# Whole turns as integers, one instruction for both squares, and norms of four items on 16 rows, in a two-layer recurrent block

### What is the reference?

```python
z = x @ W_in                                   # then a causal convolution of 4 taps, + b_conv
x_val = z[..., :D].reshape(B, L, 32, 32)
x_gate = silu(z[..., D:2*D])
p = exp(clip(score_scale * s_raw, -20, 20))
phi = x_val[..., None] * theta                 # 4 angles per value
poly = w[0] + w[1]*x5 - w[2]*x5**2
cs = cumsum(p*time_w * [poly*cos(phi), poly*sin(phi), 1], axis=1)
re, im = cs_re / den, cs_im / den
mean_sq = (sum(re**2) + sum(im**2)) / 256      # per head, over 32 channels x 4 angles
rsq = rsqrt(mean_sq + 1e-5)
y = (re * rsq * n_re) @ W_re + (im * rsq * n_im) @ W_im
out = (y * x_gate) @ W_out
```

### What does the change do?

Four things are changed. ScalarE writes the angle in turns as a 32-bit integer, which rounds it, and VectorE's subtraction reads that integer; the instruction that took the magic constant away is gone. The two sums of a step lie side by side in one tile, so one ScalarE instruction squares both and one GpSimd instruction copies both carries. The squares of four items are summed into 16 rows of PM, one row per head; Ln and Exp run once per four items on these 16 rows, and matmuls spread each item's rows back to 128 for VectorE, which multiplies y a second time; the first product is PY with the gate alone. The output rows of the first half start four steps later, and their normalization, turn and load move one step on and to the next row's place, so that of row 6 comes after the last step.

```diff
@@ -79,10 +79,18 @@
     c["c_kexp"] = kex.reshape(64, 8 * 128)
-    bo = np.zeros((128, 128), BF16NP)
-    for r in range(128):
-        bo[r, (r // 32) * 32:(r // 32) * 32 + 32] = 1
-    c["c_bones"] = bo
+    sel = np.zeros((128, 96), BF16NP)
+    spread = np.zeros((16, 4, 128), BF16NP)
+    for i in range(4):
+        for r in range(128):
+            sel[r, i * 16 + i * 4 + r // 32] = 1
+            spread[i * 4 + r // 32, i, r] = 1
+    for g in range(2):
+        for j in range(16):
+            sel[16 * g + j, 64 + g * 16 + j] = 1
+            sel[32 + 16 * g + j, 64 + g * 16 + j] = 1
+    c["c_msel"] = sel
+    c["c_rexp"] = spread.reshape(16, 512)
     return c
@@ -765,8 +773,14 @@
 
-    j, q = divmod(s - 35, 4)
+    j, q = divmod(s - 39, 4)
     return (j, q) if 0 <= j < 7 else (None, None)
+
+
+def spread_norms(s):
+
+    g, q = divmod(s - 19, 16)
+    return (4 * g + 2 * q, 4 * g + 2 * q + 1) if 0 <= g < 3 and q < 2 else ()
 
@@ -779,10 +793,12 @@
             users.append(("bc", it + 1))
+        users += [("rs", i) for i in spread_norms(s)]
         j, q = out_step(s)
...
     users.append(("out", 7))
+    users += [("rs", i) for i in range(12, 16)]
     return {u: n % 2 for n, u in enumerate(users)}
@@ -846,11 +862,13 @@
             load_x(0)
+        if q == 0 and j > 0:
+            turn(j - 1)
+            load_x(j)
         if q == 0:
             store(j)
-        if q == 2:
-            turn(j)
-            load_x(j + 1)
+    turn(6)
+    load_x(7)
     store(7)
@@ -894,11 +912,10 @@
         if s < 32:
-            for r in range(2):
-                ci = 2 * s + r
-                gp.wait_ge(S[f"v_scan{r}"], s + 1)
-                gp.tensor_copy(m["carr"][:, ci:ci + 1],
-                               m[f"cs{r}{s % 2}"][:, W - 1:W]).then_inc(S["g_carry"], 1)
+            gp.wait_ge(S["v_scan1"], s + 1)
+            gp.tensor_copy(m["carr"][:, 2 * s:2 * s + 2],
+                           bass.AP(m[f"cs{s % 2}"], W - 1, [[2 * W, 128], [W, 2]])).then_inc(
+                               S["g_carry"], 1)
         if kind is not None:
@@ -956,32 +973,43 @@
         it, mm = divmod(s, 4)
-        h, c = divmod(it, 8)
+        g, i = divmod(it, 4)
         k = s % 2
-        if mm == 0:
-            if it > 0:
-                te.wait_ge(S["a_lm"], it)
+        if s % 16 == 0:
+            if g > 0:
+                te.wait_ge(S["a_lm"], g)
             for x in range(2):
-                a = h * W + x * 512
-                te.matmul(PM[:, x * 512:(x + 1) * 512], m["kexp"][:, c * 128:(c + 1) * 128],
+                a = g // 2 * W + x * 512
+                te.matmul(PM[0:16, x * 512:(x + 1) * 512],
+                          m["msel"][0:64, 64 + g % 2 * 16:80 + g % 2 * 16],
                           m["d2"][:, a:a + 512], start=True, stop=False)
...
             for x in range(2):
-                ins = te.matmul(PM[:, x * 512:(x + 1) * 512], m["bones"][:],
-                                m[f"sq{r}{k}"][:, x * 512:(x + 1) * 512], start=False,
-                                stop=(mm == 3 and r == 1))
-        if mm == 3:
+                ins = te.matmul(PM[0:16, x * 512:(x + 1) * 512],
+                                m["msel"][:, i * 16:(i + 1) * 16],
+                                m[f"sq{k}"][:, r * W + x * 512:r * W + (x + 1) * 512],
+                                start=False, stop=(s % 16 == 15 and r == 1))
+        if s % 16 == 15:
             ins.then_inc(S["p_msq"], 1)
         if mm == 0 and it > 0:
-            te.wait_ge(S["v_y"], it)
+            te.wait_ge(S["v_y0"], it)
         for r in range(2):
...
                                 m["wyb"][:, (r * 4 + mm) * 128:(r * 4 + mm + 1) * 128],
-                                m[f"cs{r}{k}"][:, x * 512:(x + 1) * 512],
+                                m[f"cs{k}"][:, r * W + x * 512:r * W + (x + 1) * 512],
                                 start=(mm == 0 and r == 0), stop=(mm == 3 and r == 1))
         ins.then_inc(S["p_y"], 1)
+
+    def spread_norm(it):
+        P = take("rs", it, "v_y", it + 1)
+        te.wait_ge(S["a_rn"], it // 4 + 1)
+        for x in range(2):
+            ins = te.matmul(P[:, x * 512:(x + 1) * 512],
+                            m["rexp"][:, it % 4 * 128:(it % 4 + 1) * 128],
+                            m["rn"][:, x * 512:(x + 1) * 512], start=True, stop=True)
+        ins.then_inc(S["p_rs"], 1)
 
@@ -1011,13 +1039,17 @@
             spread(it + 1)
+        for i in spread_norms(s):
+            spread_norm(i)
         j, q = out_step(s)
...
     project_out(7, take("out", 7, "v_mul", 8))
-    places = [(PS[:, 0:1024], held[0]), (PS[:, 1024:2048], held[1]), (PY, (S["v_y"], 16)),
-              (PM, (S["a_lm"], 16))]
+    for i in range(12, 16):
+        spread_norm(i)
+    places = [(PS[:, 0:1024], held[0]), (PS[:, 1024:2048], held[1]), (PY, (S["v_y0"], 16)),
+              (PM, (S["a_lm"], 4))]
     for i in range(8, 16):
@@ -1046,20 +1078,14 @@
 
-    def turns(s):
-        v.wait_ge(S["a_u"], s + 1)
-        f = m[f"frac{s % 2}"][:]
-        step.up(v.tensor_scalar(out=f, in0=f, scalar1=MAGIC, scalar2=None,
-                                op0=ALU.subtract))
-        return step.n
-
-    def rest(s, turned):
+    def rest(s):
         it, mm = divmod(s, 4)
...
         f = m[f"frac{s % 2}"][:]
-        v.wait_ge(step.sem, turned)
-        v.scalar_tensor_tensor(out=f, in0=m[f"xv{it % 2}"][:], scalar=thd[:, th:th + 1], in1=f,
-                               op0=ALU.mult, op1=ALU.subtract).then_inc(S["v_frac"], 1)
+        v.wait_ge(S["a_u"], s + 1)
+        v.scalar_tensor_tensor(out=f, in0=m[f"xv{it % 2}"][:], scalar=thd[:, th:th + 1],
+                               in1=f.bitcast(I32), op0=ALU.mult,
+                               op1=ALU.subtract).then_inc(S["v_frac"], 1)
 
@@ -1080,23 +1106,23 @@
             if s < 34:
-                v.wait_ge(S["g_carry"], 2 * s - 2)
-        v.tensor_tensor_scan(m[f"cs{r}{s % 2}"][:], vr[:], vr[:], init, ALU.add,
+                v.wait_ge(S["g_carry"], s - 1)
+        v.tensor_tensor_scan(m[f"cs{s % 2}"][:, r * W:(r + 1) * W], vr[:], vr[:], init, ALU.add,
                              ALU.bypass).then_inc(S[f"v_scan{r}"], 1)
 
-    def finish_y(it):
+    def gated(it):
         h, c = divmod(it, 8)
-        gr = m["gr"]
-        v.wait_ge(S["a_rn"], it + 1)
-        if it > 0:
-            v.wait_ge(S["v_y"], it)
-        v.tensor_tensor(gr[:], m[f"gate{it % 2}"][:], m["rn"][:], ALU.mult).then_inc(
-            S["v_gr"], 1)
-        v.wait_ge(S["v_gr"], it + 1)
         v.wait_ge(S["p_y"], 4 * it + 4)
...
             v.wait_ge(S[f"d_tp{(c - 2) % 4}"], 16 * ((c - 2) // 4 + 1))
-        v.tensor_tensor(y_of(K, h, c), PY, gr[:], ALU.mult).then_inc(S["v_y"], 1)
+        v.tensor_tensor(y_of(K, h, c), PY, m[f"gate{it % 2}"][:], ALU.mult).then_inc(
+            S["v_y0"], 1)
+
+    def normed(it):
+        y = y_of(K, it // 8, it % 8)
+        v.wait_ge(S["v_y0"], it + 1)
+        v.wait_ge(S["p_rs"], it + 1)
+        v.tensor_tensor(y, ring_ps(K, "rs", it), y, ALU.mult).then_inc(S["v_y"], 1)
 
@@ -1134,31 +1160,34 @@
     poly(0)
-    rest(0, turns(0))
+    rest(0)
     for s in range(NS):
         it, mm = divmod(s, 4)
-        more = s + 1 < NS
+        j, q = out_step(s)
         values(s, 0)
-        if more:
-            turned = turns(s + 1)
         values(s, 1)
-        if more:
-            rest(s + 1, turned)
+        if s + 1 < NS:
+            rest(s + 1)
         scan(s, 0)
         if mm == 1 and it > 0:
-            finish_y(it - 1)
+            gated(it - 1)
         scan(s, 1)
...
             poly(it + 1)
-        j, q = out_step(s)
+        for i in spread_norms(s):
+            normed(i)
         if q == 0:
+            if j > 0:
+                normalize(j - 1)
             gate_out(j, ring_ps(K, "out", j))
...
             moments(j)
-        if q == 2:
-            normalize(j)
+    gated(NI - 1)
+    moments(6)
+    normalize(6)
     gate_out(7, ring_ps(K, "out", 7))
-    finish_y(NI - 1)
+    for i in range(12, 16):
+        normed(i)
     for i in range(8, 18):
@@ -1196,7 +1224,7 @@
             if it >= 2:
-                a.wait_ge(S["v_gr"], it - 1)
+                a.wait_ge(S["v_y0"], it - 1)
             a.activation(m[f"gate{b}"][:], ring_ps(K, "cv", n), AF.Silu, bias=bias,
@@ -1207,9 +1235,8 @@
             a.wait_ge(S["a_abs"], s - 1)
-        a.activation(m[f"frac{s % 2}"][:], m[f"xv{it % 2}"][:], AF.Identity,
-                     bias=m["magic"][:, 0:1], scale=m["thd"][:, th:th + 1]).then_inc(
-                         S["a_u"], 1)
+        a.activation(m[f"frac{s % 2}"][:].bitcast(I32), m[f"xv{it % 2}"][:], AF.Identity,
+                     bias=0.0, scale=m["thd"][:, th:th + 1]).then_inc(S["a_u"], 1)
 
@@ -1232,20 +1259,20 @@
             a.wait_ge(S["p_y"], s - 1)
-        for r in range(2):
-            ins = a.activation(m[f"sq{r}{k}"][:], m[f"cs{r}{k}"][:], AF.Square, bias=0.0,
-                               scale=1.0)
```

(61 more changed lines are left out.)

### What did one profiled run look like?

How to read it: one execution, slowest core, us unless ns; L and a number is a source line. 1 busy time by engine, 2 the same in 40 slices (tenths; PEclk the granted TensorE clock), 3 DMA queues, 4 the chain that set the end, 5 groups by cost and what they waited for, 6 DMA issues and landing times.

```text
span 2293.9 us, 24959 instructions; the slowest of 8 cores (2283.0 to 2293.9 us)
## 1 busy us (share of the span) xinstructions
PE 1631.1 (71%) x7314; PEld 650.7 (28%) x7445; DVE 1362.8 (59%) x1789; ACT 1248.1 (54%) x1441; POOL 175.9 (8%) x244
## 2 busy tenths in 40 slices
PE   0066457666666664669999987897387888876786
PEld 0022122222222221234444433233263222321222
DVE  8788589999988888644331026236564434342654
ACT  1474288989878877521111123123254777777783
POOL 1000032333100000000000000000020000000000
PEclk9987777787866777779999999899558999998998
DMA  6453311010131311454541031001121000002233
GB/s 165 107 113 60 51 23 28 14 28 14 28 65 37 61 34 32 113 139 74 92 74 28 1 47 22 5 10 23 18 47 33 10 15 10 15 6 46 74 100 112
DMA packets 103707, 113.34 MB, mean 49 GB/s; under 512 B 80148, under 2 KB 80564, under 8 KB 101496
## 3 DMA queue, kind: packets, MB, share of 16 engines
q1 hardware_dynamic: 91192, 71.05, 12.4%
q0 software_dynamic: 12384, 40.69, 11.2%
HBM read 115.96 MB, written 16.81 MB: 58 GB/s over the span
## 4 chain that ended last, share of the span: by engine, by line
PE 42%; DVE 22%; ACT 17%; issue 15%; DMA 2%; DVEq 1%; ACTq 0%; SPq 0%; POOL 0%; POOLq 0%; another core or an unknown queue 0%
PE PS L1384 10%; PE PS L1400 5%; DVE cs L1084 4%; PE PS L2005 3%; PE PS L2052 3%; PE PS L2027 3%; PE PS L1607 3%; PE PS L992 3%; PE PS L929 2%; ACT wgu L2257 2%; DVE rt L1630 2%; ACT pt L2257 2%; PE PS L941 2%; ACT sqr L1693 1%; DVE frac L1061 1%
## 5 line engine op out<-in xcount | busy, mean ns | idle before, releaser
L1384 PE MATMUL PS<-xn_fm,wgu 128*128 128x512 bf16 x1003 | 221.1, 380 | 1.3 <-issue 0.2
L971 PE MATMUL PS<-sq,bones 128*128 128x512 bf16 x254 | 94.6, 511 | 123.8 <-ACT sq L1236 123.3
L929 PE MATMUL PS<-xn_fm,wz 128*128 128x512 bf16 x499 | 131.3, 418 | 27.8 <-SPq L2310 24.7
L1084 DVE TENSOR_TENSOR_SCAN cs<-vr,carr 128x1024 bf16<-128x1024 bf16 x64 | 147.5, 2336 | 0.0
L2257 ACT ACTIVATE wgu<-PS,negb 128x1024 bf16<-128x1024 f32 (+2 forms) x128 | 122.4, 986 | 44.6 <-PE PS L2027 44.5
L1084 DVE TENSOR_TENSOR_SCAN cs<-vr 128x1024 bf16<-128x1024 bf16 x64 | 143.5, 2274 | 0.0
L2257 ACT ACTIVATE pt<-PS,negb 128x1024 bf16<-128x1024 f32 (+2 forms) x128 | 121.4, 978 | 38.2 <-PE PS L2027 38.2
L1480 ACT ACTIVATE rl<-PS 128x1024 bf16<-128x1024 f32 x32 | 32.8, 1025 | 199.0 <-PE PS L1384 199.0
L1384 PEld LDWEIGHTS PS<-xn_fm,wgu 128*128 128x128 bf16 x1024 | 100.5, 98 | 121.6 <-issue 1.8
L2005 PE MATMUL PS<-RQ,wgu 128*128 128x512 bf16 x500 | 127.2, 397 | 9.3 <-DVE RV L2201 8.4
L1236 ACT ACTIVATE sq<-cs 128x1024 bf16<-128x1024 bf16 x128 | 127.7, 1045 | 5.4 <-DVE cs L1084 4.9
(11 more groups left out here) (303 smaller groups left out, 3285.2 us busy)
## 6 DMA issues: line engine op xcount, KB each, us to landing
wz<-l_wz POOLq DMA_DIRECT2D x32, 384.0 KB, 5.3
xt<-x SPq DMA_DIRECT2D x8, 1024.0 KB, 7.0
wgu<-l_wgu POOLq DMA_DIRECT2D x8, 1024.0 KB, 11.7
wgu<-l_wproj POOLq DMA_DIRECT2D x32, 256.0 KB, 3.9
RQ<-x SPq DMA_DIRECT2D x16, 512.0 KB, 5.0
out<-RQ SPq DMA_DIRECT2D x16, 512.0 KB, 3.7
xres<-x SPq DMA_DIRECT2D x10, 512.0 KB, 4.7
x<-sgt SPq DMA_DIRECT2D x10, 512.0 KB, 2.6
```

The source lines that it names most:

```text
L929: ins = te.matmul(P[:, s * 512:(s + 1) * 512], wz[:, dc * 128:(dc + 1) * 128], m["xn_fm"][:, a:a + 512], start=(dc == 0), stop=(dc == 7))
L971: ins = te.matmul(PM[:, x * 512:(x + 1) * 512], m["bones"][:], m[f"sq{r}{k}"][:, x * 512:(x + 1) * 512], start=False, stop=(mm == 3 and r ...
L1084: v.tensor_tensor_scan(m[f"cs{r}{s % 2}"][:], vr[:], vr[:], init, ALU.add, ALU.bypass).then_inc(S[f"v_scan{r}"], 1)
L1384: ins = te.matmul(PS[:, bb + f * 512:bb + (f + 1) * 512], w[:, dc * 512 + f * 128:dc * 512 + (f + 1) * 128], X[:, dc * T + tt * 512:dc * T ...
```

### How fast was the old version?

| | |
|---|---|
| time, median of 3 runs | 2295.74 us (2293.0 to 2408.2) |
| time of the profiled execution | 2295.98 us |
| its span in the profile (slowest core) | 2293.9 us |
| spans of the 8 cores | 2283.0 to 2293.9 us |
| busy: TensorE, VectorE, ScalarE, GpSimd | 71%, 59%, 54%, 8% |
| the recurrence's steps | about 289 to 939 us |
| busy in 524 to 600 us: VectorE, ScalarE, TensorE | 70.7, 67.8, 49.1 of 76 us |
| busy in 700 to 800 us: the same | 85.7, 78.3, 68.7 of 100 us |
| granted TensorE clock in these two stretches | 0.80, 0.71 |

### What did the forecast say?

The prediction took VectorE to bound the recurrence: 38 + 29 - 9 = 58 us less in the loop, about 10 more in the tail, so 48 us less. It predicted 2248 us, between 2228 and 2270.

### What happened to the run time?

Change in run time: -1.3%.

The changed kernel took 2264.43 us (median of 4 executions, 2262.49 to 2265.49). Its ratio to the kernel before is 0.9869, with a 95% interval of 0.9845 to 0.9892: 1.3% or 30 us faster, less than the 2% and the 48 us forecast, and inside the range of 2228 to 2270. Some executions run in a second, slower state (of the kernel before, those of 2346 and 2408 us), and every time and ratio in this document leaves these out.

A forecast was written before the change was run, and what follows sets the result against it.

The forecast's parts named there:

- The subtraction on VectorE: In every recurrence step, VectorE loses one subtraction of 0.69 us, about 0.6 of step length: 64 x 0.6 = 38 us less.
- The waits that the grouped norms should end: In the loop, ScalarE sheds twelve of sixteen Ln and Exp pairs, ending VectorE waits of 1.8 us an item: 29 us.
- VectorE's work, forecast at 38 less and 9 more: In the loop, 38 us less for the subtraction; 0.55 x 16 = 9 us more as second PSUM products replace small ones.
- The tail: After the loop, four norms and output item 6 must finish before the projection's second half: about 10 us more.
- The joined square and carry copies: In the recurrence, the joined square and halved GpSimd copies save little, as neither ends a wait.
- The other side: ScalarE, with output rows' table loads, becomes the limit; sine and cosine late every step, longer tail: no shorter than 2300 us.

The follow-up runs named there:

- run 4: Not a follow-up run: in "Ln and Exp run 4 times and not 16" it is a verb, for Ln and Exp running once per four items.

### Why the prediction had the right main cause and too large a gain

The main cause of the gain is that ScalarE writes the whole turns as integers, which takes one subtraction per step from VectorE. The kernel took 30 us less (ratio 0.9869); with plain copies in place of the transposing ones, the integers alone took the kernel before from 2287.1 to 2263.8 us, and taking them out of the changed kernel put it from 2258.4 to 2290.3 us. Everything else in the change, measured together in that last kernel, gained nothing: it came out 3.2 us slower than the kernel before with plain copies, a difference not clear of noise, as that base is one execution. The grouped norms weren't run without the joined square and the new places of the output rows. TensorE's granted clock doesn't account for the integers' gain: with the constant the recurrence's halves took 284.5 us at a clock of 0.78 and 341.0 at 0.77, without it 265.2 at 0.80 and 328.5 at 0.76. The forecast of 48 us was too large by 18 us.

- **The subtraction on VectorE, forecast at 38 us: right in mechanism, and in size where the waits allow it.** An ordinary step went from 7.37 to 6.77 us. Alone in the kernel before, the integers brought 25.5 us in the loop, as VectorE's waits for the cosine, the norm and the projection grew by 15.4 us together (32.0 to 47.4). Put into the kernel that has the grouped norms already, they brought 31.8 us in the loop. So the two parts help each other: in items 1 to 3 the norm's step stays at 11.4 us with the integers alone, is 8.5 with the norms grouped and about 8 with both.
- **The waits that the grouped norms should end, forecast at 29 us: this step failed.** The loop is the steps of the 16 items; its first half has items 0 to 7, its second half items 8 to 15 with the output rows in between, and the tail runs from the last step to the first product with output row 8. The forecast put these waits at 1.8 us an item (its rows show 1.25 of them, the cosine's, in an item of the first half) and multiplied this by all 16 items. Even before the change the waits for the cosine and the norm were 16.6 us in the first half and only 4.2 in the second, so at least 10 of the 14 us forecast for the second half weren't there to end. VectorE's idle time in the loop is 65.7 us before and 65.8 after. In the first half it fell by 9 us, of which 7.4 are those two waits (16.6 to 9.2). In the second half it rose by 9, where the output rows are: the waits for their projection stayed (15.0 us for seven rows, 16.5 for six), those for the cosine rose from 3.6 to 7.0, those for the spread of the weights from 1.5 to 4.5, and a new one of 12.4 us came, while those for an output row's sums fell from 17.2 (seven rows) to 11.8 (five). The step in which a group's norm is made still takes 11.3 us, with 3.3 us of waiting.
- **The new wait was in the diff, and I didn't price it.** The load of the next row of x, which is added to an output row, was moved behind the transposing copy (turn) of the row before, in a queue that issues in order, so it leaves in the very step that needs it. Over the rows VectorE waits 17.0 us for it. Issued right after the store of the row before, it took 11.2 us off the changed kernel with plain copies (2258.4 to 2247.2) and left no such wait. How much it gives with the transposing copies, where the wait is 17.0 and not 9.6 us, wasn't measured.
- **VectorE's work, forecast at 38 less and 9 more: it fell by 42.1 us in the loop.** That is 13 more than forecast, and three terms have about 5 us each of it. Of the sixteen second products four moved to the tail, and the others cost 13.9 us against 10.2 for the small products that are gone: 3.7 more, not 9. The end of the output rows that moved to the tail is 4.6 us. The subtraction's own busy time is 43.3 us, where the forecast counted 38 of step length. (Overlap between instructions makes these sums rough.)
- **The tail, forecast at 10 us more: it was 12.2, in part by luck.** From the last step to the first product with row 8 it went from 24.5 to 36.7 us. It holds output row 6's end, the four last norms (two pairs of 2.4 us) and 4.11 us of the late row of x, which the forecast didn't count. With the early load it is 3.4 us shorter (plain copies, 35.4 to 32.0).
- **The joined square and carry copies, forecast as little: right.** Alone they changed the time from 2287.1 to 2287.9 us.
- **The other side didn't come.** ScalarE's own table loads for the deviations of the output rows (6 of 1.28 us, and back) were feared to make sine and cosine late in every step. In the ordinary steps of item 1 none was late: they take 6.77 and 6.79 us, with no wait in VectorE's rows. In the second half the waits for the cosine grew, but by 3.4 us in all.

Put together: work 42.1 less where 29 was forecast, waits unchanged where 29 less was forecast, tail 12.2 more where 10 was: 30 us instead of 48. That it missed by 18 us and not by 31 is luck: the work that was counted too small hid 13 us of the error.

The Trainium skill, in "ScalarE: Activation LUTs", section "What ACT_TABLE_LOAD costs", counts about 1283 ns for a load and about 1380 ns more for a drain. The first agrees with every row here (1283). The second is not seen in this kernel. The timeline of ScalarE in the changed kernel, an output row's deviation:

```profile
713.70 1.90 ACT L1262 ACTIVATE sq<-cs 128x2048 bf16<-128x2048 bf16 x1
715.61 1.28 ACT L1291 ACT_TABLE_LOAD   x1
716.91 0.29 ACT L1291 ACTIVATE lst<-lst,epst 128x1 f32<-128x1 f32 x1
...
717.51 1.28 ACT L1248 ACT_TABLE_LOAD   x1
718.81 1.06 ACT L1248 ACTIVATE sn<-frac 128x1024 bf16<-128x1024 f32 x1
```

The load begins when the square ends and the next function when the load ends, so a switch there and back costs 2.6 us. The measurement decides: a price of 2.66 us per load would have made the fourteen dropped loads look twice as dear.

### What carries over to other kernels?

When a saving is read as "a wait that ends", look in each stage for what would be waited for next, and don't carry a wait per item from one stage to another: here waits ended in the first half and new ones came in the second. Before pricing a reordered queue, write down for each transfer which step now issues it and which step needs it; a load behind a store or a turn in such a queue inherits its waits (17.0 us here). And work that is gathered into groups is free only while other work covers it: the last group stands in the tail.

### What did the runs show of the hardware that I had not expected?

- An integer second operand costs VectorE's fused multiply and subtract nothing: 1277 ns with 32-bit floats and with 32-bit integers, 64 instructions of 128x1024 each. The Trainium skill says in "VectorE: DVE Perf Modes", section "Specifications", that integer operands are converted and exact only below 2^24; that it costs no time is what these rows add.
- The ScalarE instruction that writes the integers takes 1133 ns where the one with the magic constant took 1225 (both 128x1024, from float, 64 times). It also lost its bias operand. The Trainium skill, in "ScalarE: Activation LUTs", section "What ACT_TABLE_LOAD costs", gives about 93 ns for each per-partition pointer operand, and these 92 ns agree; by that the integer output itself costs nothing, but no run here separates the two.
- One square of 128x2048 takes 1901 ns where two of 128x1024 take 1045 each, but the two overlap and take 1.99 us together. So joining them saves 0.09 us, and not the 0.19 that the durations suggest.
- Ln over 16 partitions takes 1014 ns and over 128 partitions 1024. Grouping four items on 16 rows saves because Ln and Exp run 4 times and not 16, not because the tile is smaller.
- Matmuls that fill 16 columns of weights take as long as those that fill 128: 376 ns is the shortest and 634 the longest of either, with 512 moving columns each. The means, 492 and 511 ns, mix stretches of either clock.
